# Attention pass of a graph network: target part of the logits as a product of its own, bias added by VectorE, and four sets of gathers moved between stages

## The edit

The `w_ad` product becomes one: `w_ad` is the stationary operand and the turned target rows of all four tiles (512 columns) stream past it, into the bank that held them. ScalarE copies its 4x512 result out and a DMA stores it to `ad_d`; `gat_weights` reads it back and adds it to the logits before the leaky relu. The bias product goes; VectorE adds the bias where ScalarE copied to `sums`. Both engines' work is staggered anew. The edge ids and the flags from them are made in the attention pass. The target rows of steps 45 to 48 are gathered in the attention pass, into places of `dst_kept` that are free by then. `gat_sums` makes its four one-hot tiles by one instruction. The counters of VectorE's stepwise waits become one semaphore.

```diff
 def gin_nodes
-            for t in range(STEPS + 1):
-                if t < STEPS:
+            for t in range(EARLY + 1):
+                if t < EARLY:
                     gather(t)
...
 def gat_rows, GpSimd
                 pool.indirect_dma_start(g[:, k * GROUP + j, :], None, K["x1"],
...
+                if s >= EARLY:
+                    pool.indirect_dma_start(tile(K["dst_kept"][:, s - EARLY, :], j), None, K["x1"],
+                                            bass.IndirectOffsetOnAxis(K["dst_row"][:, i:i + 1], 0),
+                                            bounds_check=NODES_PAD - 1, oob_is_err=False).then_inc(S["gathered"][k], 16)
 SyncE
+            def store_ad(s):
+                sp.wait_ge(S["gat_ad"], s + 1)
+                if s:
+                    sp.wait_ge(S["ad_out"], 16 * s)
+                sp.dma_start(K["ad_d"][:, s * W:(s + 1) * W], ad[:, s % 2, :]).then_inc(S["ad_out"], 16)
 VectorE
+            def keep(s):
+                v.wait_ge(S["gat_product"], s + 1)
+                for m in range(2):
+                    i = s * GROUP + 2 * m
+                    ins = v.tensor_tensor(G[:, i:i + 2, :], pX[s % 2][m][:], bias[:].unsqueeze(1).to_broadcast([P, 2, XT_W]), ALU.add)
+                ins.then_inc(S["gat_kept"], 1)
...
-            for s in range(STEPS):
-                stats(s)
-                scale(s)
+            for s in range(STEPS + 3):
+                if 0 <= s - 1 < STEPS:
+                    scale(s - 1)
+                if s < STEPS:
+                    stats(s)
+                if s == 2:
...
+                if 0 <= s - 3 < STEPS:
+                    keep(s - 3)
 ScalarE
-            def keep(s):
+            def target_part(s):
                 act.wait_ge(S["gat_product"], s + 1)
-                for m in range(2):
-                    i = s * GROUP + 2 * m
-                    ins = act.activation(G[:, i:i + 2, :], pX[s % 2][m][:], ACT.Identity)
-                ins.then_inc(S["gat_kept"], 1)
-
-            for s in range(STEPS + 2):
+                if s >= 2:
+                    act.wait_ge(S["ad_out"], 16 * (s - 1))
+                act.activation(ad[:, s % 2, :], pT[s % 2][1][0:HEADS, :], ACT.Identity).then_inc(S["gat_ad"], 1)
+
+            for s in range(STEPS + 3):
+                if 0 <= s - 1 < STEPS:
+                    normed(s - 1)
+                if 0 <= s - 2 < STEPS:
+                    turned(s - 2)
+                if 0 <= s - 3 < STEPS:
+                    target_part(s - 3)
                 if s < STEPS:
                     deviation(s)
-                    normed(s)
-                if 0 <= s - 1 < STEPS:
-                    turned(s - 1)
-                if 0 <= s - 2 < STEPS:
-                    keep(s - 2)
 TensorE, turn and product
                 if s >= 2:
                     pe.wait_ge(S["gat_hT"], s - 1)
+                    pe.wait_ge(S["gat_ad"], s - 1)
...
-                for j in range(GROUP):
-                    o = pX[s % 2][j // 2][:, j % 2, :]
-                    pe.matmul(o, tile(hT[:, s % 2, :], j), K["w_cat"][:], start=True, stop=False, skip_group_check=True)
-                    pe.matmul(o, K["one3"][:], K["xt_bias"][:], start=False, stop=False, skip_group_check=True)
-                    ins = pe.matmul(o[:, D:XT_W], tile(hT[:, s % 2, :], GROUP + j), K["w_ad"][:], start=False, stop=True,
-                                    skip_group_check=True)
+                pe.matmul(pT[s % 2][1][0:HEADS, :], K["w_ad"][:], hT[:, s % 2, W:2 * W], start=True, stop=True)
+                for j in range(GROUP):
+                    ins = pe.matmul(pX[s % 2][j // 2][:, j % 2, :], tile(hT[:, s % 2, :], j), K["w_cat"][:], start=True, stop=True)
                 ins.then_inc(S["gat_product"], 1)
 def gat_sums, VectorE
-                for j in range(GROUP):
-                    i = s * GROUP + j
-                    ins = v.tensor_scalar(tile(oh[:, b, :], j), K["iota"][:], K["seg"][:, i:i + 1], None, ALU.is_equal)
-                ins.then_inc(S["hot"], 1)
+                v.tensor_tensor(oh[:, b, :].rearrange("p (j n) -> p j n", j=GROUP),
+                                K["iota"][:].unsqueeze(1).to_broadcast([P, GROUP, P]),
+                                K["seg"][:, s * GROUP:(s + 1) * GROUP].unsqueeze(2).to_broadcast([P, GROUP, P]), ALU.is_equal
+                                ).then_inc(S["hot"], 1)
```

More of the change, by code:

```diff
@@ L29 @@
 RING = 3
+EARLY = 45
 TYPES = 16
@@ L179, in _ @@
         def _(v):
-            step = stepper(v, S["setup_vector"], vec)
+            step = stepper(v, S["vector_step"], K["steps"])
             v.memset(K["eps"][:], EPS)
@@ L916, in _ @@
             if how == "totals":
-                step = stepper(v, S["e1_vector"], [0])
+                step = stepper(v, S["vector_step"], K["steps"])
                 v.wait_ge(S["e1_edge_sum"], STEPS)
@@ L1011, in gat_matrices @@
     S, G = K["sem"], K["gat_in"]
-    step = stepper(v, S["gat_vector"], [0])
+    step = stepper(v, S["vector_step"], K["steps"])
     v.wait_ge(S["gat_loaded"], 16 * K["gat_loads"])
@@ L1119, in _ @@
             for k in range(RING):
-                pool.wait_ge(S["dst_rows"][k], 64 * len(range(k, STEPS, RING)))
-                pool.wait_ge(S["dst_out"][k], 16 * len([t for t in range(KEPT, STEPS) if t % RING == k]))
+                pool.wait_ge(S["dst_rows"][k], 64 * len(range(k, EARLY, RING)))
+                pool.wait_ge(S["dst_out"][k], 16 * len([t for t in range(KEPT, EARLY) if t % RING == k]))
         @block.vector
@@ L1150, in result @@
                 v.scalar_tensor_tensor(o, t, 0.0, o, ALU.max, ALU.add).then_inc(S["node_xo"], 1)
-            step = stepper(v, S["gin_vector"], [0])
+            step = stepper(v, S["vector_step"], K["steps"])
             v.tensor_copy(v3[:], K["v_col"][:].to_broadcast([P, SPLIT])).then_inc(S["gin_v3"], 1)
@@ L1230, in gat_rows @@
     S = K["sem"]
-    uses = {k: K["gathers"][k] for k in range(DEEP)}
+    landed = {}
     for s in range(STEPS):
-        K["gathers"][s % DEEP] += 64
+        K["gathers"][s % DEEP] += 64 if s < EARLY else 128
+        landed[s] = K["gathers"][s % DEEP]
     with ExitStack() as st:
@@ L1241, in gat_rows @@
         pX = [[c.ps(f"gat_pX{b}{m}", [P, 2, XT_W]) for m in range(2)] for b in range(2)]
+        bias = c.sb("gat_bias_rows", [P, XT_W]); ad = c.sb("gat_ad", [HEADS, 2, W])
         G = K["sums"][:].rearrange("p (i w) -> p i w", w=XT_W)
+        N, L = HALF, 2 * P
+        ids = c.sb("gw_ids", [N, 3, L], I32); idf = c.sb("gw_idf", [N, 3, L])
+        same, nxt, end, pen, flags = (K[m] for m in ("gw_same", "gw_next", "gw_end", "gw_pen", "gw_flags"))
         block = st.enter_context(nc.Block())
@@ L1254, in _, with load @@
                                         bounds_check=NODES_PAD - 1, oob_is_err=False).then_inc(S["gathered"][k], 16)
+                if s >= EARLY:
+                    pool.indirect_dma_start(tile(K["dst_kept"][:, s - EARLY, :], j), None, K["x1"],
+                                            bass.IndirectOffsetOnAxis(K["dst_row"][:, i:i + 1], 0),
+                                            bounds_check=NODES_PAD - 1, oob_is_err=False).then_inc(S["gathered"][k], 16)
         @block.sync
         def _(sp):
-            for s in range(KEPT, STEPS):
+            for n, name in enumerate(("prv_r", "dst_r", "nxt_r")):
+                sp.dma_start(ids[:, n, :], A[name]).then_inc(S["gw_loaded"], 16)
+            def load(s):
                 k = s % RING
@@ L1262, in _ @@
                 sp.dma_start(gd[:, k, :], K["x2_dst"][s * P:(s + 1) * P, :]).then_inc(S["dst_in"][k], 16)
+            def store_ad(s):
[3 more added lines that the diff above has]
+                sp.dma_start(K["ad_d"][:, s * W:(s + 1) * W], ad[:, s % 2, :]).then_inc(S["ad_out"], 16)
+            for s in range(STEPS + RING + 2):
+                if KEPT <= s < EARLY:
+                    load(s)
+                if s - RING - 2 >= 0:
+                    store_ad(s - RING - 2)
+            sp.wait_ge(S["ad_out"], 16 * STEPS)
         def edge_rows(s, j):
@@ L1267, in edge_rows @@
                 return g[:, (s % DEEP) * GROUP + j, :]
-            return tile(K["dst_kept"][:, s, :] if s < KEPT else gd[:, s % RING, :], j - GROUP)
+            if KEPT <= s < EARLY:
+                return tile(gd[:, s % RING, :], j - GROUP)
+            return tile(K["dst_kept"][:, s if s < KEPT else s - EARLY, :], j - GROUP)
         @block.vector
@@ L1273, in stats @@
                 b, k = s % 2, s % DEEP
-                v.wait_ge(S["gathered"][k], uses[k] + 64 * (s // DEEP + 1))
-                if s >= KEPT:
+                v.wait_ge(S["gathered"][k], landed[s])
+                if KEPT <= s < EARLY:
                     v.wait_ge(S["dst_in"][s % RING], 16 * len([t for t in range(KEPT, s + 1) if t % RING == s % RING]))
@@ L1292, in scale @@
                 v.scalar_tensor_tensor(nm[:, b, :], mv[:, b, :, 0], -1.0, rs[:, b, :], ALU.mult, ALU.mult).then_inc(S["gat_nm"], 1)
```

(63 more changed lines are left out.)

3 lines of the change are left out of this document (2 added, 1 removed).

## What the kernel has to compute

```
x = x + L0(relu(layernorm(x)))                 # messages and a GRU
x = x + L1(relu(layernorm(x)))                 # out = relu((h + sum + v) @ W)
h = relu(layernorm(x))                         # L2, attention with 4 heads
xt        = h @ W.T + bias                     # heads of 32
alpha     = leaky_relu(sum(xt[src]*a_src) + sum(xt[dst]*a_dst), 0.2)
ex        = exp(alpha - segment_max(alpha, dst)[dst])
weight    = ex / (segment_sum(ex, dst)[dst] + 1e-16)
x         = x + segment_sum(xt[src] * weight, dst)
x = x + L3(relu(layernorm(x)))                 # two mean aggregations
```

## Where the time went without the edit

| what | us |
|---|---|
| kernel, median of 3 (3410.07 to 3424.09) | 3410.12 |
| profiled execution | 3416.57 |
| its span | 3413.8 |
| first and last gather of target rows in the node stage (start) | 1365.0, 1652.2 |
| first and last gather of source rows in the attention pass (start) | 1662.7, 1980.8 |
| ScalarE in one step of that pass: 8 normalized tiles, two copies to `gat_hT`, `gat_sd` | 3.09, 1.05, 0.30 |
| ScalarE's wait from `gat_sd` to the first normalized tile | 0.47 |
| VectorE, tensor_tensor of 98x1280 and of 98x1024 float32 | 1.49, 1.23 |
| VectorE's wait for the edge ids in `gat_weights` (`gw_idf`) | 22.6 |

### One profiled run, no edit

The page is one execution under the profiler, slowest core; times in us unless marked ns, Lnnn a source line. Parts: engine busy times, 40 slices in busy tenths (PEclk is TensorE's granted clock), DMA queues, the critical chain, the costliest instruction groups (busy, mean ns, idle before and its releaser), DMA issues. The chain is left out here.

```text
span 3413.8 us, 66348 instructions
## 1 busy us (share of the span) xinstructions
PE 2809.6 (82%) x17104; PEld 2235.2 (65%) x17104; DVE 2245.2 (66%) x8035; ACT 1853.0 (54%) x4076; POOL 2250.8 (66%) x3038
## 2 busy tenths in 40 slices
PE   5887999999995777997399973665557789899999
PEld 4664666666664776776278762555457789877799
DVE  7776777787775444886233338889966656566565
ACT  9994666676664554443377741278853336533233
POOL 6774898898986774777765511444457755577655
PEclk8998999999997998999555555699989999999999
DMA  3222444444444777999212210078877879899899
GB/s 72 59 59 67 143 154 153 153 151 155 150 140 143 254 242 243 370 395 354 74 52 73 74 28 0 1 260 296 314 242 248 254 255 330 294 361 352 306 323 326
DMA packets 408312, 676.12 MB, mean 198 GB/s; under 512 B 61797, under 2 KB 116018, under 8 KB 407938
## 3 DMA queue, kind: packets, MB, share of 16 engines
q1 hardware_dynamic: 367586, 585.83, 49.8%
q0 software_dynamic: 40352, 86.06, 9.0%
HBM read 380.04 MB, written 265.91 MB: 189 GB/s over the span
## 5 line engine op out<-in xcount | busy, mean ns | idle before, releaser
L859 POOL DMA_INDIRECT e_rows<-h,src_row x392 | 402.2, 1026 | 119.3 <-issue 115.6
L1643 POOL COPY s_win<-sums 128x128 f32 x784 | 197.4, 295 | 174.6 <-PE s_pW L1747 151.1
L937 ACT ACTIVATE e_side_T<-e_pT 128x512 f32<-128x512 f32 x196 | 106.7, 595 | 364.7 <-PE e_pT L986 360.1
L892 DVE TENSOR_TENSOR sums<-sums,e_pS 128x128 f32 x588 | 169.7, 289 | 194.5 <-PE e_pS L978 121.0
L978 PE MATMUL e_pS<-e_hot,e_rows 128*128 128x128 f32 x1176 | 176.9, 297 | 132.0 <-DMA e_rows<-h,src_row 101.5
L1252 POOL DMA_INDIRECT gat_rows_in<-x,src_row x196 | 195.3, 996 | 130.3 <-ACT gat_h L1313 72.9
L978 PEld LDWEIGHTS e_pS<-e_hot,e_rows 128*128 128x128 f32 x1176 | 153.1, 204 | 153.9 <-DMA e_rows<-h,src_row 116.3
L174 POOL DMA_INDIRECT e_rows<-in_x,src_row x196 | 200.5, 1023 | 71.7 <-issue 59.1
L859 POOL DMA_INDIRECT e_rows<-g,src_row x196 | 196.2, 1001 | 59.7 <-issue 56.6
L1702 ACT ACTIVATE s_zr<-s_pW 128x512 f32<-128x512 f32 x196 | 117.1, 597 | 201.2 <-PE s_pW L1747 201.2
L1643 POOL COPY gn_win<-sums 128x128 f32 x392 | 123.0, 354 | 150.5 <-PE gn_pW L1745 142.4
(11 more groups left out here) (325 smaller groups left out, 8618.6 us busy)
## 6 DMA issues: line engine op xcount, KB each, us to landing
e_side_rows<-h SPq DMA_DIRECT2D x196, 256.0 KB, 4.5
gru_x<-in_x SPq DMA_DIRECT2D x98, 256.0 KB
gru_win<-sums SPq DMA_DIRECT2D x392, 64.0 KB, 1.8
x<-gru_x SPq DMA_DIRECT2D x98, 256.0 KB
h<-gru_h SPq DMA_DIRECT2D x98, 256.0 KB, 2.0
q<-e_side_out SPq DMA_DIRECT2D x98, 256.0 KB
gin_x<-x SPq DMA_DIRECT2D x98, 256.0 KB
gin_q<-q SPq DMA_DIRECT2D x98, 256.0 KB
```

Of the source, the lines that this page charges most:

```text
L859: pool.indirect_dma_start(g[:, k * GROUP + j, :], None, table, bass.IndirectOffsetOnAxis(K["src_row"][:, i:i + 1], 0), bounds_check=NODES_ ...
L892: v.tensor_tensor(z, z, tile(pS[s % 2], j), ALU.add).then_inc(S["added"], 1)
L1643: ins = pool.tensor_copy(tile(win[:, q % 2, :], j), Z[:, bass.ds(at[j], P)])
```

## Forecast, written ahead of the run

It took TensorE to bound the attention pass and VectorE gat_sums, with TensorE idle while GpSimd gathers before the pass. Terms: -23 + 7 - 70 - 25 - 4 + 3 = -112 us, so 3298 us, range 3262 to 3335.

## Measured

New time over old: 0.9728, so faster.

The changed kernel takes 3321.42 us (median of 4, 3316.51 to 3325.39) beside 3411.03 us, a ratio of 0.9728 with a 95% interval of 0.9699 to 0.9757: some 90 us less. The profiled execution took 3318.03 us, its span is 3316.2 us.

What follows compares the result with a forecast made beforehand.

Steps and rivals of the forecast that it cites:

- the new TensorE step: Attention pass: new target product 1.76 us, four w_cat products 1.8, 5.3 in all; 6.1 at lower clock with ScalarE's copy awaited.
- The step of the prediction that counted columns: Attention pass, TensorE: at 1.72 ns a column, 1024 columns take 1.76 us and 1056 take 1.8.
- 5.5 us for ScalarE and 5.2 for GpSimd: Attention pass at a higher clock: ScalarE would bind at 5.5 us a step, with GpSimd at 5.2.
- The 70 us of the forecast: Attention pass: saving taken over 49 steps, chosen between 51 and 81 us.
- its cases of 51 (lower clock) and 81 us (higher clock): Attention pass: steps of 6.1 us at the lower clock save 51 us; 5.5 us at the higher save 81.
- The forecast that the copy of the target part and the transposes form a loop: Attention pass: the next transposes wait for ScalarE's copy out of their bank, about 0.75 us more a step.
- the rival of 3435 us: Attention pass: ScalarE and TensorE loop without overlap, 5.3 + 3.09 us or more a step, costing 60 us; slower given 0.02.
- the lead of "up to five steps": Attention pass, last four steps: GpSimd's lead hides most of 16 moved gathers of 1.3 us; some 7 us show.
- 25 us were forecast: gat_sums, bound by VectorE: one 0.7 us one-hot for four taking 1.2 us saves 25 us over 49 steps.
- the 1.2 us of the four old ones: gat_sums: four one-hot instructions a step, from 42.3 us for 35 steps.
- 4 us from the early ids: gat_weights: ids made early save 4 us.
- the added relu pass and the landing of the last store: Cost term set against the early ids' gain: together they take 3 us back.

## Review

### Why the prediction was right on the time, and where its reasons were wrong

The forecast was 3298 us in a range of 3262 to 3335, and 3321.42 us was measured: 90 us less where 112 were summed. The stage that gave most of the time was named rightly, but the part of the change that gave it was not, and some of the agreement is luck: the pass gave more than forecast, the gathers and the one-hots less.

**The main cause: the bias product of 3 rows.** The stretch of the attention pass fell from 371.8 to 296.0 us; 4.9 us of that are the edge ids made early, 70.9 the pass itself. The prediction put it down to the new form of the target product (w_ad at rest, 512 columns past it) and priced the new TensorE step whole, at 5.3 us; it never priced the two parts one by one. The kernel before with nothing changed but the bias, added by VectorE (which takes over ScalarE's copy with it) instead of by a product in each tile, took 3333.86 us beside 3414.08, a ratio of 0.9768 where the whole change has 0.9728. Its stretch lasted 279.8 us. At the lower clock a tile's products took 1.39 us with the bias product and 0.87 us without it; four tiles a step, that is 2.1 us, and TensorE's step falls from 7.15 to about 5.2 us, no more than GpSimd needs for its four gathers. The 0.0039 that is left is what the one-hots gave (below): the bias and the one-hots make up the whole 90 us, and the rest of the change nets nothing that can be told.

**w_ad at rest bought nothing.** With the target product put back into the changed kernel, the stretch took 297.5 us instead of 296.0. At the upper clock the four pairs of products with w_ad moving took 1.85 us, and the one product at rest plus the four others 2.12 us. The step of the prediction that counted columns (1024 for the new product, 1056 for the four others) came out near the rows (the new product took 1.73 to 1.87 us at the lower clock, 1.76 were forecast), and had no number for the old form. Nor is the new form free: ScalarE's copy of the target part takes 0.57 us a step and makes ScalarE the limit. With all gathers in the node stage the pass took 279.4 us to the last copy to `sums`; the kernel with the bias moved alone, without that copy, took 272.9. Where the bias product stays, w_ad at rest may help: the changed kernel with the bias product put back had a stretch of 322.7 us, against 371.8 before. That run also has the new order of work, the early ids and the copy to `sums` on VectorE, so the share of w_ad is not shown. Gains that end at the same next limit don't add up: behind TensorE stand ScalarE at 5.3 us and GpSimd at 5.2.

**What binds after, and the clock.** Forecast were 5.5 us for ScalarE and 5.2 for GpSimd if the clock rises; steps took 5.28 us, and 5.48 where the clock was at the lower level for part of the step. The mean granted clock rose from 0.50 to 0.85 (windows 1700 to 1720 and 1700 to 1750 us). The higher clock is not what the gain needed: with the bias moved alone, six steps in a row at 0.50 took 5.07 to 5.28 us. The 70 us of the forecast lie between its cases of 51 (lower clock) and 81 us (higher clock). The case that came is the second: with all gathers in the node stage the pass to the last copy fell from 364.8 to 279.4 us, 85.4 us against 81. The forecast that the copy of the target part and the transposes form a loop held: from 1700 to 1880 us the transposes waited for that copy 33 times, 50.5 us together. At 5.3 us a step the loop is hidden behind ScalarE, and the rival of 3435 us, in which it would not overlap with the normalizing, did not come about. (Its own terms, 60 us more in the pass and the other gains, give 3428 us.)

**The moved gathers came back almost in full.** The prediction took 23 us off the node stage and let 7 show in the pass. The node stage's side gave 17.9 us, since GpSimd waited 13.1 us for the new block where it had waited 6.5. In the pass, VectorE waited 17.6 us for the moved rows. With the four sets put back into the node stage the kernel took 3325.42 us at the same ratio, 0.9728, and the pass 281.4 us, 14.6 less. The step that failed is the lead of "up to five steps". GpSimd may fill five slots, but a slot is held until ScalarE has normalized its rows, and when it began the late sets it was 14.0 us ahead of VectorE, 2.6 steps of 5.3 us. The late sets then took 41.3 us, while VectorE would have come to the last of them after 14.0 and three more steps, some 30 us: 11 us short by this estimate, beside 14.6 measured. At the old step of 7.15 us the same 2.6 steps and three more would have been 40 us, enough but for about 1.

**The one-hots: right mechanism, half the size.** 25 us were forecast. With the four instructions put back the kernel took 13 us more (0.9767 against 0.9728), and the stage 127.8 us instead of 114.6. The term that was mis-sized is the new instruction. It was taken at 0.7 us, its undisturbed length (median 0.685), while the 1.2 us of the four old ones is a mean over disturbed and undisturbed steps. The mean of the new one is 0.894 us, for it stretches up to 1.58 us; 49 x (1.19 - 0.89) is 15 us. All 13 of 47 that began during a product of GpSimd were stretched, to 1.05 us and more, and ended 0.54 to 0.55 us after it; none of the others was. The four small ones of before did the same: 0.87 us together in most steps, 1.65 to 1.7 us where a product of GpSimd ran for about 1 us beside them. That GpSimd is the cause is read from this order in the rows; no run took its products away. The Trainium skill, page GPSIMD Engine Reference, section Specifications, has GpSimd's interfaces to the on-chip memory SBUF shared with VectorE, with contention where VectorE's instruction has two inputs in SBUF, as this one has. By the 0.68 against 1.53 us the trace agrees.

**The small terms.** The forecast had 4 us from the early ids and 3 us back for the added relu pass and the landing of the last store. The ids gave 4.9 us, which the table shows in the stretch of the pass. The weights stretch became 1.0 us longer: the leaky relu is a pass of its own (1.22 us), the target part read back from DRAM is waited for 2.57 us, and `gw_alpha` is a shorter copy (1.07 us instead of 1.77). The stretch behind took 8.1 us more in the one trace; with the tables at their old addresses nothing changed (ratio 0.9729), and the same code took 1187.8 to 1206.7 us there from run to run, so it is spread.

The sum as it is now: -75.8 in the stretch of the pass, -17.9 before it, -13.0 in the sums, +1.0 in the weights, +8.1 of spread behind, -97.6 us between the two spans; the medians differ by 90.

### What to carry to other kernels

Price the parts of a change one by one with the rows of the kernel before, above all the one that looks small: a bias product of 3 rows made up 0.52 of the 1.39 us of a tile. The time from the start of one tile to the start of the next shows it, the duration of its row (0.29 us) does not. Before work is moved to an engine "with a lead", read the lead from the rows in us and compare it with the new step time: a ring of five slots was a lead of 14.0 us here, and the faster step had eaten it. And when two prices are subtracted, take both as means or both as undisturbed.

### What was not expected of the hardware

- The bias product is one bf16 product of 3 rows that lasts 0.29 us, yet it lengthened a tile's chain by 0.52 us at the lower clock (1.39 against 0.87). At the upper clock it is 0.29 us beside w_ad at rest (0.58 against 0.29), and 0.36 beside w_ad moving: 0.81 in one early step of the kernel before (clock 0.99), 0.45 with the target product put back. The first pair of rows is from the kernel before, the second from that run:

```profile
1690.78 0.47 PE L1357 MATMUL gat_pX<-w_cat,gat_hT 128*128 128x132 f32 x2
1691.59 0.47 PE L1357 MATMUL gat_pX<-w_cat,gat_hT 128*128 128x132 f32 x2
```

```profile
1803.97 0.47 PE L1411 MATMUL gat_pX<-w_cat,gat_hT 128*128 128x132 f32 x2
1804.42 0.47 PE L1411 MATMUL gat_pX<-w_cat,gat_hT 128*128 128x132 f32 x2
```

- TensorE's clock stood at the lower level (0.50) while the profile had it busy 20.00 of 20 us with the products of the kernel before, and at 0.85 while it was busy 36.10 of 50 us after. With the bias moved alone it was 0.69 at 145.82 of 180 us. The Trainium skill, page TensorE: Matmul & The Clock Gate, part 1, says that activity releases the clock. With activity read as the profile's busy time, the trace doesn't agree; what moved the clock here was not isolated.
- VectorE's wide one-hot took 0.68 us, but 1.05 to 1.53 us whenever it began during a product of GpSimd, and it then ended 0.54 to 0.55 us after that product.
- The wait of GpSimd at the start of the attention pass's block grew from 6.50 to 13.08 us, though its own last store ended sooner. In the runs it is seen as a start of the pass between 1643.7 and 1645.0 us in all five kernels with the gathers moved.
